# Query, key and value projections by one level of Strassen's scheme, and five waits moved, in a fused attention and feed-forward kernel on eight cores

## The chip, the cores and the metric

The kernel runs on the 8 cores of one Trainium2 chip, each with its own tokens and, for the feed-forward part, its own weights; no core waits for another. A core has five engines with their own instruction streams that meet at semaphores: PE (TensorE, matrix products into eight PSUM banks), DVE (VectorE), ACT (ScalarE), POOL (GpSimd) and SP (which here issues most transfers). The metric is the device time of the slowest core in microseconds. Three runs of the kernel before took 3103.34, 3343.66 and 3423.12 us (median 3343.66); the profiled execution took 3105.08 us.

## What is computed

```
x = x + attention(layernorm(x), Wq, Wk, Wv, Wo, bo, betas, mem, z)
x = x + h2(layernorm(x))     # h1 = x W1^T + b1, h2 = h1 W2^T + b2: no nonlinearity between

q, k, v = split(x Wq^T), split(x Wk^T), split(x Wv^T)       # 4 heads of 256
p = softmax(causal(q k^T));  attn = p v
sq = elu(q) + 1
A_mem = (sq mem) / (sq z + 1e-6)
out = sigmoid(beta) A_mem + (1 - sigmoid(beta)) attn;  out = out Wo^T + bo
```

x is 16 x 2048 x 1024, two sequences of 2048 tokens to a core; h1 has 4096 columns, and each core has its own W1 and W2.

## The kernel before, in words

Every large product is made in bf16 from high and low halves (hi = bf16(a), lo = bf16(a - hi)) as three products, hi hi, hi lo and lo hi, summed in PSUM. So each operand has to be split once: ACT makes the high half, DVE or POOL the low one. A tile of a result is one PSUM bank, 128 x 512.

**Setup** (lines 332 to 543). Since there is nothing between the two feed-forward layers, W1 and W2 are folded into one 1024 x 1024 matrix. It takes 64 steps (n = 0 to 63, two halves of the output of 32 steps each), each one 24 matmuls (L503) on a row block of W1 and of W2 that SP loaded (L341, L345) and ACT and DVE split (L380, L382, L421, L425); `w1f`, `w1hl` are double buffered. Beside them Wq, Wk, Wv are loaded into `wsin` and split into the two halves that lie in `ra` and `rb` for the whole next stage, Wo is split and stored, the layer norm statistics of the first blocks are made (L259), and at n = 34 SP issues the eight loads of x transposed of block 0 (L303). After steps 31 and 63 the eight banks are split into `mst` (L410, L477), ahead of the next step's instructions on ACT and DVE; L513 makes the bias.

**Projections** (L542 to L796). Eight blocks n of 512 tokens. A block has 24 tiles: 8 of q, 8 of k (output features down, tokens across), 8 of v (tokens down). A tile is 24 matmuls at L753: 8 chunks of the contraction by 3 products. Its bank, T % 4, is copied to `qst` as high half by ACT (L620), DVE subtracts for the low half (L670), POOL issues the store (L786, L793). For the q tiles elu + 1 is made too (L625, L679, L682), its product with z is gathered in `zb` (L689, L694), and after tiles 3, 5, 7 and 9 PE makes the memory product of a head, `a_mem` (L724, 12 matmuls, and L731, one in f32) into banks 4, 5 and 6. It waits for `dve_am` of the product before. ACT copies the denominator (L607), and DVE takes its reciprocal (L647) and makes the two results (L653) as the first thing of its next tile. Next to this the layer norm of the next block is made on the k tiles (L225, L229, L237, L242).

**Attention** (L821 to L1128). 320 score tiles in steps s: PE makes the score tile g = s (L1033), ACT copies it to a ring (L922), DVE keeps the running maximum (L984); the exponent is taken (L933, L935) after DVE has subtracted the maximum (L970), DVE makes the low half (L998), POOL sums (L1111), and 24 steps after its scores PE multiplies with v (L1070). The results of a block leave PSUM by L914.

**Tail** (L1134 to L1376). Alternating groups of 8 tiles: W (Wo, L1300) of block n and Y (folded feed-forward, L1320) of block n - 1. The squares for the second layer norm are summed by POOL (L1373), and PE makes the variance with L1338 after tile t = 3.

The order of the work is written out by hand, by the position of each instruction in the engine's loop over steps.

## Time and profile before

| | |
|---|---|
| runs | 3103.34, 3343.66, 3423.12 us |
| profiled execution, time | 3105.08 us |
| its span on the slowest core (5) | 3103.5 us |
| spans of the eight cores | 3094.2 to 3103.5 us |
| PE busy | 2995.9 us, 97% |
| DVE, ACT, POOL busy | 55%, 33%, 30% |
| setup, projections, attention, tail | 371, 1119, 884, 729.5 us |

The span runs from the first to the last instruction; 1.6 us lie around it. The stages follow one another on PE, whose first matmul of each stage marks the borders at 371, 1490 and 2374 us. A busy PE is not PE at its peak: rows give a matmul's duration with its latency (380 ns for 128 x 512), while matmuls of 512 columns follow each other in 216 ns, which the chain of work shows as a sum.

### The profile page before, as it was taken

The page shows a single profiled execution, that of the slowest core. Times are in us where ns is not written, and L with a number is a line of the kernel's source. Part 1 is how long each engine was busy: PE and PEld are TensorE (multiplying, and loading weights), DVE is VectorE, ACT ScalarE, POOL GpSimd, SP SyncE. Part 2 cuts the span into 40 slices and gives each one's busy share as a digit, 9 for nine tenths or more (in the row PEclk, how much of TensorE's full clock was granted, in tenths as well). Part 3 has the DMA queues.
Part 4 walks back from the last instruction along what each step waited for, and adds up shares of the span by engine and source line. Part 5 has one row for each costly group of instructions (what it writes and reads, how often), then busy time and mean ns, then how long its engine had stood idle before and what let it go on. Part 6 is the DMA issues. An engine that isn't in the chain of part 4 may idle for free.

```text
span 3103.5 us, 45085 instructions; the slowest of 8 cores (3094.2 to 3103.5 us)
## 1 busy us (share of the span) xinstructions
PE 2995.9 (97%) x14704; PEld 1459.1 (47%) x14704; DVE 1709.5 (55%) x2540; ACT 1025.2 (33%) x1861; POOL 945.6 (30%) x992
## 2 busy tenths in 40 slices
PE   8989999999999999999999999999998999999998
PEld 3434444444444444444555555555554444444443
DVE  6657564645546364643578777777874433332332
ACT  3434322222212222211466666566653201110110
POOL 0000111112121211122355665665555322222221
PEclk9999999999999999999999999999999999999999
DMA  7877713232231313114322322313233221222101
GB/s 234 232 212 215 222 69 102 70 107 80 97 116 62 112 69 99 68 55 149 109 95 111 105 94 89 123 69 109 96 123 113 99 66 57 75 72 75 46 19 48
DMA packets 102646, 322.91 MB, mean 104 GB/s; under 512 B 14864, under 2 KB 16144, under 8 KB 96016
## 3 DMA queue, kind: packets, MB, share of 16 engines
q1 hardware_dynamic: 73360, 227.73, 22.9%
q0 software_dynamic: 29056, 92.30, 8.3%
q8 instruction: 121, 1.98, 0.3%
q14 instruction: 109, 0.89, 0.1%
HBM read 210.93 MB, written 109.05 MB: 103 GB/s over the span
## 4 chain that ended last, share of the span: by engine, by line
PE 86%; issue 4%; POOL 4%; ACT 2%; DVE 2%; DMA 0%; SPq 0%; ACTq 0%; DVEq 0%; POOLq 0%
PE pb L753 32%; PE pb L1300 10%; PE pb L503 10%; PE pb L1320 9%; PE pb L1033 9%; PE pb L1070 8%; PE pb L724 3%; POOL ssac L1373 2%; POOL mixf L1119 1%; PE pb L1092 1%; PE pb L1050 1%; PE pb L731 1%; ACT sring L935 1%; DVE sring L970 1%; DVE mixf L964 1%
## 5 line engine op out<-in xcount | busy, mean ns | idle before, releaser
L753 PE MATMUL pb<-ln,ra 128*128 128x512 bf16 x2560 | 644.7, 380 | 0.0
L1111 POOL TENSOR_TENSOR psr<-psr,sring 128x512 f32<-128x512 f32 (+3 forms) x288 | 335.6, 1165 | 263.9 <-ACT sring L935 257.4
L670 DVE TENSOR_TENSOR qst<-pb,qst 128x512 bf16<-128x512 f32 x192 | 132.7, 691 | 481.2 <-ACT qst L620 332.6
L753 PEld LDWEIGHTS pb<-ln,ra 128*128 128x128 bf16 x2560 | 251.2, 98 | 311.2 <-issue 21.5
L503 PE MATMUL pb<-w2hl,w1hl 128*128 128x512 bf16 x1536 | 338.9, 384 | 22.1 <-DVE w2hl L425 22.1
L620 ACT CAST qst<-pb 128x512 bf16<-128x512 f32 x192 | 112.6, 586 | 688.5 <-PE pb L753 688.5
L753 PE MATMUL pb<-rb,ln 128*128 128x512 bf16 x1536 | 332.8, 379 | 0.0
L1320 PE MATMUL pb<-ln,rb 128*128 128x512 bf16 x1344 | 303.2, 388 | 0.0
L786 POOL DMA_DIRECT2D qk_s<-qst x128 | 87.8, 686 | 656.1 <-DVE qst L670 656.1
L998 DVE TENSOR_TENSOR pring<-sring,pring 128x512 bf16<-128x512 f32 (+1 forms) x320 | 268.0, 838 | 7.3 <-ACT sring L935 7.1
L933 ACT ACTIVATE pring<-sring 128x512 bf16<-128x512 f32 (+1 forms) x320 | 181.2, 566 | 219.9 <-DVE sring L970 201.3
L503 PEld LDWEIGHTS pb<-w2hl,w1hl 128*128 128x128 bf16 x1536 | 151.7, 99 | 208.5 <-issue 31.9
L984 DVE TENSOR_TENSOR mxr<-pb,mxr 128x512 f32<-128x512 f32 (+3 forms) x288 | 171.8, 597 | 120.1 <-ACT sring L922 116.8
L753 PEld LDWEIGHTS pb<-rb,ln 128*128 128x128 bf16 x1536 | 150.3, 98 | 181.2
L1070 PE MATMUL pb<-pring,rb 128*128 128x512 bf16 (+2 forms) x960 | 208.6, 356 | 20.1 <-ACT mixf L914 11.4
L1320 PEld LDWEIGHTS pb<-ln,rb 128*128 128x128 bf16 x1344 | 134.1, 100 | 174.2 <-issue 24.3
L1070 PE MATMUL pb<-pring,ra 128*128 128x512 bf16 (+2 forms) x960 | 204.6, 350 | 7.8 <-ACT mixf L914 7.2
L1033 PE MATMUL pb<-rb 128*128 128x512 bf16 (+2 forms) x960 | 203.2, 348 | 7.5 <-DVE mxr L984 7.5
L1033 PE MATMUL pb<-ra 128*128 128x512 bf16 (+2 forms) x960 | 199.5, 347 | 6.5 <-DVE mxr L984 6.5
L1243 DVE SCALAR_TENSOR_TENSOR outb<-pb,beT,x 128x512 f32<-128x512 f32 x64 | 47.9, 749 | 265.9 <-PE pb L1320 265.9
L753 PE MATMUL pb<-ln,rb 128*128 128x512 bf16 x512 | 194.0, 379 | 0.0
L970 DVE TENSOR_TENSOR sring<-sring,pb 128x512 f32<-128x512 f32 (+1 forms) x320 | 190.8, 596 | 0.0
(120 smaller groups left out, 3842.3 us busy)
## 6 DMA issues: line engine op xcount, KB each, us to landing
...
qk_s<-qst POOLq DMA_DIRECT2D x128, 256.0 KB, 2.5
...
v_s<-qst POOLq DMA_DIRECT2D x128, 128.0 KB, 2.4
...
```

The lines of the kernel that those rows point to most:

```text
L503: inst = e.matmul(pb[it][:], a_, b_, start=(c == 0 and p == 0), stop=(c == NI - 1 and p == 2))
L670: e.tensor_tensor(qst[T % 4][:, 512:1024], pb[T % 4][:], qst[T % 4][:, 0:512], op=OP.subtract).then_inc(dve_lo, 1)
L753: inst = e.matmul(pb[T % 4][:], st_, mv_, start=(c == 0 and p == 0), stop=(c == NCH - 1 and p == 2))
L933: e.activation(pl(g, 0, c0), sl(g, c0), AF.Exp).then_inc(act_ph, 1)
L970: e.tensor_tensor(sl(g, c0), sl(g, c0), pb[(3, 7)[n % 2]][:, c0:512], op=OP.subtract).then_inc(dve_sub, 1)
L984: e.tensor_tensor(mx[:, c0:512], pb[g % 3][:, c0:512], mx[:, c0:512], op=OP.max).then_inc(dve_mx, 1)
L998: e.tensor_tensor(pl(g, 1, c0), sl(g, c0), pl(g, 0, c0), op=OP.subtract).then_inc(dve_pl, 1)
L1033: inst = e.matmul(pb[g % 3][:, c0:512], reg[:, ko:ko + 128], reg[:, qo + c0:qo + 512], start=(c == 0 and p == 0), stop=(c == 1 and p == 2 ...
L1070: inst = e.matmul(pb[4 + c][:, c0:512], reg[:, vo:vo + 128], pl(g, p % 2, c0), start=(i == 0 and p == 0), stop=(g == LAST[n] and p == 2))
L1111: e.tensor_tensor(ps[:, c0:512], ps[:, c0:512], sl(g, c0), op=OP.add).then_inc(pool_sum, 1)
L1300: inst = e.matmul(bank[:], ra[:, so:so + 128], reg[:, mo:mo + 512], start=(c == 0 and p == 0), stop=(c == NCH - 1 and p == 2))
L1320: inst = e.matmul(bank[:], rb[:, so:so + 128], ln_tile(n, p % 2, c), start=(c == 0 and p == 0), stop=(c == NCH - 1 and p == 2))
```

## The change

**Projections.** Two blocks of 512 tokens are now one pair (4 pairs). Weights and x are cut into quarters, and of a 2 x 2 group of result tiles seven products are made in place of eight. Product k has its own sum of weight quarters (table `A_SUM`) and of x quarters (`B_SUM`), each split into high and low halves, five of seven being real sums and two plain quarters. A tile is now 12 matmuls (4 chunks of the contraction by 3), and a pair has 84 tiles: 8 groups of 7 for q and k, then 28 for v, product by product. The four results of a group are gathered in f32 in SBUF: ACT copies a product to one or two parts at k = 0, 1, 2 (`COPIES`), DVE adds it from PSUM to others (`ADDS`, eight additions in a group), and k = 3, 4, 5, 6 each finish one result, which then is split as before, now with the low half of q and k on POOL. elu + 1 is made from the finished results, its low half on POOL. `a_mem` comes after k = 2 and k = 5 of groups 1 to 4 of a pair, for the head of the group before, and the result pair `amb` has one buffer in place of two.

**Weight sums.** POOL forms the sums (`set_sum`), ACT the high halves (`set_hi`), DVE the low ones (`set_lo`). The v sums and the first two of eight q, k groups are made in setup, the other six during the first pair; all are stored, and from pair 2 on each group is loaded again by SP, as are the v sums in every pair. The x sums of pair 0 are made in setup steps 54 to 63, three in a step, those of the next pair on the v tiles of each pair. Wo's split moves from setup to the second pair. `ra` and `rb` now exist only from the attention on.

**Five waits moved.** (1) `betas` is loaded and its sigmoid made after the first steps, not ahead of them. (2) The splitting of the folded banks after step 31 comes behind the split of step 32's weights, and x's loads are spread one to a step. (3) In attention DVE takes the running maximum first in a step, and subtracts the maximum one step earlier (`LS` = 20 where `LU` = 21 was). (4) PE waits for the two copies of a finished block one by one. (5) In the tail the variance product of blocks 1 to 6 comes after tile 5 in place of tile 3.

```diff
--- before.py
+++ after.py
...
+    PROD = (1, 2, 3, 6, 5, 4, 7)
+    A_SUM = {1: ((0, 0), (1, 1), OP.add), 2: ((1, 0), (1, 1), OP.add),
+             3: ((0, 0), None, None), 6: ((1, 0), (0, 0), OP.subtract),
+             5: ((0, 0), (0, 1), OP.add), 4: ((1, 1), None, None),
+             7: ((0, 1), (1, 1), OP.subtract)}
+    B_SUM = {1: ((0, 0), (1, 1), OP.add), 2: ((0, 0), None, None),
+             3: ((0, 1), (1, 1), OP.subtract), 6: ((0, 0), (0, 1), OP.add),
+             5: ((1, 1), None, None), 4: ((1, 0), (0, 0), OP.subtract),
+             7: ((1, 0), (1, 1), OP.add)}
+
+    COPIES = ((0, 3), (2,), (1,), (), (), (), ())
+    ADDS = ((), ((3, OP.subtract),), ((3, OP.add),), ((3, OP.add),),
+            ((1, OP.add), (0, OP.subtract)), ((2, OP.add), (0, OP.add)),
+            ((0, OP.add),))
+    DONE = (None, None, None, 3, 1, 2, 0)
+    ORDER = (3, 1, 2, 0)
+
...
+    def tile_at(T):
+
+        q = T % 84
+        if q < 56:
+            return q // 28, q // 7 % 4, q % 7
+        return 2, (q - 56) % 4, (q - 56) // 4
+
...
+    def set_sum(e, st, i):
+        v = sum_no(st, i)
+        if v is None:
+            return
+        op = (B_SUM[PROD[i // 4]] if st[0] == "X" else A_SUM[PROD[i]])[2]
+        raw_ready(e, st)
+        if v >= 4:
+            e.wait_ge(dve_cl, lo_of_sum[v - 4])
+        e.tensor_tensor(shaped(st, tmp[v % 4][:]), quarter(st, i, 0),
+                        quarter(st, i, 1), op=op).then_inc(pool_cs, 1)
+
+    def set_src(e, st, i):
+        v = sum_no(st, i)
+        if v is None:
+            raw_ready(e, st)
+            return quarter(st, i, 0)
+        e.wait_ge(pool_cs, v + 1)
+        return shaped(st, tmp[v % 4][:])
+
+    def set_hi(e, st, i):
+        src = set_src(e, st, i)
+        target_free(e, st, i)
+        e.copy(shaped(st, target(st, i, 0)), src).then_inc(act_ch, 1)
+
+    def set_lo(e, st, i):
+        src = set_src(e, st, i)
+        e.wait_ge(act_ch, BASE[st] + i + 1)
+        e.tensor_tensor(shaped(st, target(st, i, 1)), src,
+                        shaped(st, target(st, i, 0)), op=OP.subtract
+                        ).then_inc(dve_cl, 1)
...
+    def items_at(n):
+
+        out = []
+        for st, first in ((("V", 0), 8), (("V", 1), 13), (("V", 2), 18),
+                          (("V", 3), 23), (("W", 0), 28), (("W", 1), 35)):
+            for i in range(7):
+                if n == first + i // 2:
+                    out.append((st, i))
+        for i in range(28):
+            if n == 54 + i // 3:
+                out.append((("X", 0), i))
+        return out
 
...
     def setup_sync(e):
-        e.dma_start(out=betab[:], in_=beta_in.partition_broadcast(128)
-                    ).then_inc(ld_beta, 16)
         for n in range(2 * NI):
             osl, c, s = n // NI, n % NI, n % 2
...
-            k = w_at(n)
-            if k >= 0:
-                if k >= 1:
-                    e.wait_ge(dve_wsl, k)
-                e.dma_start(out=wsin[:], in_=w_r[k // 8][k % 8]
-                            ).then_inc(ld_ws, 16)
+            if n in (6, 12, 17, 22):
+                load_raw(e, ("V", (n - 5) // 5))
+            if n in (27, 34):
+                load_raw(e, ("W", (n - 27) // 7))
             k = x_at(n)
...
-                load_xt(e, 0)
-        load_xt(e, 1)
+            if 24 <= n < 40:
+                load_xt(e, (n - 24) // 8, n % 8)
+        load_raw(e, ("W", 2))
 
     def setup_scalar(e):
-        e.wait_ge(ld_beta, 16)
...
-            if 41 <= n < 57 and n % 2 == 1:
-                ln_hi(e, 0, (n - 41) // 2, ln0)
-            if c == NI - 1:
-                for it in range(8):
-                    g = osl * 8 + it
-                    e.wait_ge(pe_fin, g + 1)
-                    if g >= 8:
-                        e.wait_ge(st_m[it], 16)
-                    e.copy(mst[it][:, 0:512], pb[it][:]).then_inc(act_m, 1)
-                    if osl == 0 and it in (2, 3):
...
+        evict(1)
 
     def setup_vector(e):
...
+            if n == NI:
+                evict(0)
...
             if n == NI:
                 e.wait_ge(ld_const, 16 * 5)
-                for w in range(2):
+                for w in range(4):
                     e.wait_ge(dve_m, w + 1)
-                    stat_pe(e, 0, w, pb[w])
+                    stat_pe(e, w // 2, w % 2, pb[w])
...
-                        in_=wost[:].rearrange("p (a d) -> p a d", a=2)
-                        ).then_inc(st_wo, 16)
+        for n in range(2 * NI):
+            if n == 33:
+                store_m(e, 0)
+            for st, i in items_at(n):
+                set_sum(e, st, i)
+                if i == 6 and st[0] != "X":
+                    store_set(e, st)
         store_m(e, 1)
...
+    def mem_at(T):
+        if T < 0:
+            return None
+        p, q = T // 84, T % 84
+        if 7 <= q < 35 and q % 7 in (2, 5):
+            return 8 * p + 2 * (q // 7 - 1) + (q % 7) // 5
+        return None
+
+
+    RAW_AT = (3, 3, 4, 4, 5, 5, 6)
...
+        for T in range(NTL + 4):
+            p, q = T // 84, T % 84
...
+                if COPIES[k]:
+                    e.wait_ge(pe_qkv, T + 1)
+                for r in COPIES[k]:
...
+                    e.copy(part(T, r)[:], pb[T % 4][:]).then_inc(act_c, 1)
+
+            a = mem_at(T - 2)
+            if a is not None:
...
+                if a >= 1:
+                    e.wait_ge(dve_am, 2 * a)
+                e.activation(denb[:], pb[6][:], AF.Identity,
+                             bias=small[:, 1:2]).then_inc(act_den, 1)
...
+        for T in range(NTL + 4):
+            p, q = T // 84, T % 84
...
+                    if COPIES[k]:
...
+                for r, op in ADDS[k]:
+                    src = (0, 2, 1, 0)[r]
+                    e.wait_ge(act_c, CA[T - step * (k - src)])
...
+                    e.tensor_tensor(part(T, r)[:], part(T, r)[:], pb[T % 4][:],
+                                    op=op).then_inc(dve_c, 1)
+
+            a = mem_at(T - 2)
+            if a is not None:
+                h = a % 8 // 2
+                e.wait_ge(act_den, a + 1)
+                e.reciprocal(denb[:], denb[:]).then_inc(dve_rz, 1)
+                e.wait_ge(dve_rz, a + 1)
+                for c in range(2):
+                    if a >= 1:
+                        e.wait_ge(st_am[c], 16 * a)
+                    e.scalar_tensor_tensor(amb[c][:], pb[4 + c][:],
+                                           gt[:, h:h + 1], denb[:],
+                                           op0=OP.mult, op1=OP.mult
+                                           ).then_inc(dve_am, 1)
...
+            for st, i in raw_items(T, 1) + row_items(T, 5):
+                set_lo(e, st, i)
+            if p + 1 < NP and T < NTL:
+                m = 2 * (p + 1)
+                if q in STAT_AT:
+                    stat_tile(e, 8 * (p + 1) + STAT_AT.index(q))
+                if q in (27, 33):
+                    stat_rs(e, m + (q - 27) // 6)
+                if 33 <= q < 41:
+                    ln_chunk(e, m, q - 33)
+                if 44 <= q < 52:
+                    ln_chunk(e, m + 1, q - 44)
...
-        for n in range(NBLK):
-            lnt = lnr[n % 2]
-            for i in range(24):
-                T = 24 * n + i
-                if i == 0:
...
+        for T in range(NTL):
+            p, q = T // 84, T % 84
+            w, j, k = tile_at(T)
+            bank_free(e, T)
+            g = q // 7
+            if g == 0:
+                e.wait_ge(dve_cl, BASE[("X", p)] + 4 * (k + 1))
+            if w < 2:
+                if p == 0:
+                    e.wait_ge(dve_cl, BASE[("W", g)] + k + 1)
+                elif k == 0:
+                    e.wait_ge(ld_wg[g], 16 * p)
+            elif j == 0:
+                e.wait_ge(ld_vk[k], 16 * (p + 1))
+            for c in range(4):
+                for s_ in range(3):
+                    xo = k * 4096 + c * 512
...
+                    inst = e.matmul(pb[T % 4][:], st_, mv_,
+                                    start=(c == 0 and s_ == 0),
+                                    stop=(c == 3 and s_ == 2))
+            inst.then_inc(pe_qkv, 1)
+            a = mem_at(T)
+            if a is not None:
+                a_mem(a)
...
     def proj_gpsimd(e):
...
+        for T in range(NTL + 4):
...
+                w, h, r = o // 16, o % 16 // 4, ORDER[o % 4]
+                e.wait_ge(act_hi, O + 1)
+                e.tensor_tensor(qs(O, 1), part(T - 1, r)[:], qs(O, 0),
+                                op=OP.subtract).then_inc(pool_lo, 1)
...
+            u = query_at(T - 3)
+            if u is not None:
...
+                e.wait_ge(act_sqh, u + 1)
+                e.tensor_tensor(t[:, 512:1024], sqf[u % 2][:], t[:, 0:512],
+                                op=OP.subtract).then_inc(pool_sql, 1)
...
+            for st, i in raw_items(T, 0) + row_items(T, 2):
+                set_sum(e, st, i)
...
-    LU, LL, LV = 21, 22, 24
+    LS, LU, LL, LV = 20, 21, 22, 24
     STEPS = NG + 30
 
-    BCAST = [max(LAST[n] + 4, LAST[n - 2] + LU + 1 if n >= 2 else 0)
+    BCAST = [max(LAST[n] + 4, LAST[n - 2] + LS + 1 if n >= 2 else 0)
              for n in range(NB)]
...
         for s in range(STEPS):
+            g = s - 1
+            if 0 <= g < NG:
+                (n, i), c0 = TILES[g], col0(g)
+                mx = mxr[n % 2]
+                e.wait_ge(act_s, g + 1)
+                if i == 0:
...
             n = block_at(s - 25)
...
-            g = s - LU
+            g = s - LS
             if 0 <= g < NG:
...
-            g = s - 1
-            if 0 <= g < NG:
-                (n, i), c0 = TILES[g], col0(g)
-                mx = mxr[n % 2]
-                e.wait_ge(act_s, g + 1)
...
-                if i == 0 and n >= 1:
-                    e.wait_ge(act_pv, 2 * n)
-                elif i == 0:
+                if i == 0 and n == 0:
                     e.wait_ge(dve_am, 8 * NBLK)
                 for c in range(2):
+                    if i == 0 and n >= 1:
+                        e.wait_ge(act_pv, 2 * n - 1 + c)
                     for p in range(3):
...
+    def var_at(n, t):
+
+        return t == (3 if n in (0, NBLK - 1) else 5)
...
-                if m >= 0 and t == 4:
+                if m >= 0 and var_at(m, t - 1):
                     e.wait_ge(pe_var, m + 1)
...
-                if m >= 0 and t == 3:
+                if m >= 0 and var_at(m, t):
                     e.wait_ge(pool_ss, 8 * (m + 1))
```

The instruction streams show it at three places.

PE, projections, tiles 3 to 6 of a block before (`L753` one tile's matmuls, `L724` and `L731` a_mem):

```order
L724 MATMUL pb<-sqhl,memhl 128x512 x11
L731 MATMUL pb<-zb,onesf 128x512 [waits dve_t]
L753 MATMUL pb<-ln,ra 128x512 [waits dve_sq]
L753 MATMUL pb<-ln,ra 128x512 x23
L753 MATMUL pb<-ln,ra 128x512 [waits dve_sq]
L753 MATMUL pb<-ln,ra 128x512 x23
L724 MATMUL pb<-sqhl,memhl 128x512 [waits dve_sql,dve_am]
```

The same after (`L1125` a tile, `L1087` and `L1094` a_mem), from the one after k = 2 to the one after k = 5:

```order
L1087 MATMUL pb<-sqhl,memhl 128x512 x11
L1094 MATMUL pb<-zb,onesf 128x512 [waits dve_t]
L1125 MATMUL pb<-xq,wq 128x512 [waits dve_c]
L1125 MATMUL pb<-xq,wq 128x512 x11
L1125 MATMUL pb<-xq,wq 128x512 [waits act_c]
L1125 MATMUL pb<-xq,wq 128x512 x11
L1125 MATMUL pb<-xq,wq 128x512 [waits act_c,dve_c]
L1125 MATMUL pb<-xq,wq 128x512 x11
L1087 MATMUL pb<-sqhl,memhl 128x512 [waits pool_sql,dve_am]
```

Between two memory products lie three tiles of 12 matmuls (four of 12 on the other side) where two of 24 lay.

DVE, the memory product's result in a block of the projections before (`L670` the low half of a tile):

```order
L242 TENSOR_TENSOR ln<-xT,ln 128x512 [waits act_lnh]
L647 RECIPROCAL denb<-denb 128x512 [waits act_den]
L653 SCALAR_TENSOR_TENSOR amb<-pb,gt,denb 128x512 [waits dve_rz,st_am2]
L653 SCALAR_TENSOR_TENSOR amb<-pb,gt,denb 128x512 [waits st_am3]
L670 TENSOR_TENSOR qst<-pb,qst 128x512 [waits act_hi]
```

After, in a later pair, group 2 (`L1002` the additions of k = 2, 3, 4 and 4; then the result of the a_mem after k = 2):

```order
L1002 TENSOR_TENSOR cs<-cs,pb 128x512 [waits pe_qkv,act_c,dve_c] x3
L1002 TENSOR_TENSOR cs<-cs,pb 128x512 [waits act_c,dve_c]
L1009 RECIPROCAL denb<-denb 128x512 [waits act_den]
L1014 SCALAR_TENSOR_TENSOR amb<-pb,gt,denb 128x512 [waits dve_rz,st_am0]
L1014 SCALAR_TENSOR_TENSOR amb<-pb,gt,denb 128x512 [waits st_am1]
```

The reciprocal now stands behind additions that wait for the tile of k = 4 to be finished (`pe_qkv`), the second tile after the memory product.

DVE, two of the last ten setup steps after (`L605`, `L609`, `L623` the fold's three instructions of a step, `L371` low halves of x sums):

```order
L623 SCALAR_TENSOR_TENSOR bacc<-w2f,b1s,bacc 128x512 [waits dve_b1]
L371 TENSOR_TENSOR xq<-tmp,xq 128x512 [waits pool_cs,act_ch] x3
L605 TENSOR_TENSOR w1hl<-w1f,w1hl 128x1024 [waits act_w1h]
L609 TENSOR_TENSOR w2hl<-w2f,w2hl 128x512 [waits act_w2h]
```

Three 512-column subtractions that wait for POOL and ACT stand in each step where, before, at most one of 1024 columns stood that waited for ACT.

## Rows read from the trace of the kernel before

**Rows 1.** Page: head line, span of the slowest core.

```profile
span 3103.5 us, 45085 instructions; the slowest of 8 cores (3094.2 to 3103.5 us)
```

**Rows 2.** Busy time by stage: stretch, its length, each engine's busy us (count), PE clock, DMA.

```profile
0.00:371.00 371.00, 344.54 (x1570) 157.22 (x1571) 233.88 (x302) 149.82 (x195) 17.60 (x32) 0.97 0.78 229
371.00:1490.00 1119.00, 1119.00 (x5167) 514.51 (x5166) 567.91 (x789) 258.53 (x440) 213.85 (x318) 1.00 0.27 89
1490.00:2374.00 884.00, 837.30 (x4866) 477.43 (x4865) 668.60 (x1119) 530.07 (x1087) 521.82 (x446) 0.98 0.28 100
2374.00:3103.50 729.50, 695.05 (x3108) 309.96 (x3106) 239.07 (x330) 86.78 (x139) 192.38 (x197) 0.97 0.20 68
```

**Rows 3.** Chain of work, 850 to 1012 us: start, length, what.

```profile
860.20 82.88 PE pb L753 x384
...
954.34 2.59 PE pb L724 x12
956.92 0.86 PE pb L731 x2
```

**Rows 4.** Groups by line and shape: busy us, mean ns of one, idle before.

```profile
L682 DVE SCALAR_TENSOR_TENSOR sqf<-pb,eb 128x512 f32<-128x512 f32 x64 | 44.2, 691 | 7.7 <-DVE eb L679 0.9
...
L259 DVE BATCH_NORM_STATS2 bst<-xnat 128x6 f32<-128x512 f32 x64 | 41.0, 683 | 27.4 <-DMA xnat<-x 27.4
...
L679 DVE TENSOR_SCALAR eb<-eb 128x512 f32<-128x512 f32 x64 | 26.7, 417 | 0.0
L694 DVE SCALAR_TENSOR_TENSOR zb<-sqf,zT,zb 128x512 f32<-128x512 f32 x32 | 24.0, 751 | 5.9 <-DVE sqf L682 5.9
...
L607 ACT ACTIVATE denb<-pb,small 128x512 f32<-128x512 f32 x32 | 22.0, 687 | 44.4 <-PE pb L731 44.2 <-issue 0.2
```

**Rows 5.** Timeline of DVE, 1000 to 1008 us: start, length, instruction, [idle before].

```profile
1001.04 3.35 DVE L647 RECIPROCAL denb<-denb 128x512 f32<-128x512 f32 x1 [0.87 <-ACT denb L607]
1004.57 1.41 DVE L653 SCALAR_TENSOR_TENSOR amb<-pb,gt,denb 128x512 f32<-128x512 f32 x2 [0.17 <-DVE denb L647]
1006.11 0.69 DVE L670 TENSOR_TENSOR qst<-pb,qst 128x512 bf16<-128x512 f32 x1
1006.72 0.68 DVE L225 TENSOR_TENSOR xT<-xT,mB 128x512 f32<-128x512 f32 x1
```

**Rows 6.** Timeline of PE, 1838 to 1850 us.

```profile
1843.16 2.70 PE L1070 MATMUL pb<-pring,rb 128*128 128x512 bf16 x6 [2.41 <-ACT mixf L914]
```

**Rows 7.** Groups by line and shape, POOL and DVE in attention, DVE in projections.

```profile
L1111 POOL TENSOR_TENSOR psr<-psr,sring 128x512 f32<-128x512 f32 x192 | 257.6, 1342 | 210.8 <-ACT sring L935 207.0 <-POOL psr L1111 0.4
L998 DVE TENSOR_TENSOR pring<-sring,pring 128x512 bf16<-128x512 f32 x224 | 214.8, 959 | 3.3 <-ACT sring L935 3.2
...
L242 DVE TENSOR_TENSOR ln<-xT,ln 128x512 bf16<-128x512 f32 x64 | 43.8, 684 | 0.0
```

**Rows 8.** Timeline of PE, 180 to 215 and 365 to 372 us.

```profile
187.77 17.36 PE L503 MATMUL pb<-w2hl,w1hl 128*128 128x512 bf16 x72 [5.84 <-DVE w2hl L425]
209.93 5.27 PE L503 MATMUL pb<-w2hl,w1hl 128*128 128x512 bf16 x12 [4.80 <-DVE w2hl L425]
...
367.17 3.54 PE L513 MATMUL pb<-onesf,bacc 128*128 128x1 f32 x16 [4.34 <-DVE mst L477]
```

**Rows 9.** Timeline of SP's queue, 189 to 198 us.

```profile
189.54 8.35 SPq L303 DMA_DIRECT2D xT<-xt  x8
```

**Rows 10.** Groups by line: DVE's instructions of a setup step.

```profile
L421 DVE TENSOR_TENSOR w1hl<-w1f,w1hl 128x1024 bf16<-128x1024 f32 x64 | 78.3, 1223 | 109.1 <-ACT w1hl L380 109.1
...
L437 DVE SCALAR_TENSOR_TENSOR bacc<-w2f,b1s,bacc 128x512 f32<-128x512 f32 x62 | 46.2, 745 | 0.0
```

**Rows 11.** PE's waits: us in total, times, longest.

```profile
PE pb L1338 <- POOL ssac L1373: 22.8, 8, 2.9
...
PE pb L1070 <- ACT mixf L914: 18.6, 9, 2.4
PE pb L1033 <- DVE mxr L984: 14.1, 15, 1.5
```

808 lines of the change are left out of this document (502 added, 306 removed).

## The prediction

> **What bounds the kernel now.** I read the page's head first: a span of 3103.5 us on the slowest core [rows 1], in an execution of 3105.1 us. That is 7% below the median of the runs shown (3343.7), and beside the lowest of them (3103.3); the sum is made against 3105.1 and holds for executions like it. The busy times by stage [rows 2] then say which engine to follow: PE is busy for the whole 1119 us of the projections, with the clock at 1.00, and for 93 to 95% of the other stages, with clocks of 0.97 and 0.98. DVE has 51% in the projections, POOL 19%. So the kernel is PE bound, and the projections are PE alone: 384 matmuls follow each other in 82.88 us, 0.216 us each [rows 3], a tile of 24 takes 5.18 us, 192 tiles 995 us of the 1119; 32 memory products of 2.59 + 0.86 = 3.45 us [rows 3] take 110 more. What PE loses outside is in its waits [rows 8, 11].
>
> **Products, on the path.** 336 tiles of 12 matmuls take 336 x 2.59 = 870 us where 192 x 5.18 = 995 stood: **-124**. That is only got if everything else now fits into a tile of 2.59 us. Two things do not.
>
> *The memory product, later pairs.* Banks 4 to 6 are single, so each a_mem waits for `dve_am` of the one before. Before, two tiles (10.4 us) and the product itself lay between starts, 13.8 us; DVE came to its reciprocal at once. Now it is 3.45 + 3 x 2.59 = 11.2 us from the one after k = 2 to the one after k = 5. In DVE's stream the reciprocal stands behind two additions that wait for tile k = 4. Counting from the first product's start: tile 4 ends at 3.45 + 2 x 2.59 = 8.6; two additions at DVE's pace of 0.61 [rows 5] with their semaphores 1.3; reciprocal 3.35, 0.17, results 1.41 [rows 5]: 14.9. PE wanted it at 11.2 and stands for **3.7 us**. From there to the next product are 3.45 + 4 x 2.59 = 13.8 us; ACT makes the denominator (0.69 [rows 4]) only behind the copies of tile k = 0, so the chain is 8.6 + two copies 1.1 + 0.69 + 4.93 + hand-overs 0.2 = 15.5: **1.75 us**. After such a wait PE runs slower for a while: after 2.41 us of waiting six matmuls took 2.70 us, 0.45 each, the lower level of 1.2 GHz instead of 2.4 [rows 6]. In the tail, clock 0.97 over 729.5 us [rows 2] with eight waits of 2.85 us [rows 11] makes 2.7 us a wait; those six matmuls alone lost 1.4. I take 2 for a wait of 3.7 and nothing for one of 1.75. A pair has four of the first and three of the second: 4 x 5.7 + 3 x 1.75 = 28 us, three pairs **+84**. Bounds: 3 x 20 = 60 without any clock loss, and 3 x (4 x 6.4 + 3 x 4.45) = 117 with 2.7 at every wait.
>
> *The first pair* has the weight sums too. DVE in a query group: 8 additions 4.9, four queries of 0.42 + 0.69 + 0.75 [rows 4] 7.4, two results 9.9, seven low halves 4.3, two statistics tiles 2.8 (twice 0.68 [rows 4]) = 29.3 us, and waiting for POOL: its two-input instructions meet 13 of POOL's of 1.34 us. In attention the same kind of DVE instruction beside POOL takes 0.96 us where it takes 0.68 in the projections [rows 7], 0.28 more; for some 13 of them 3.6. That is 33 of PE's 25.0 (7 x 2.59 + 2 x 3.45): 8, and 2 of clock, three times, 7 for the last wait, 3 in each of groups 5 and 6 (additions 4.9, low halves 4.3, layer norm 8.3, POOL 3.6: 21 of 18.1): **+43**. Bounds: 28, as the other pairs, and 65, if the sums' loads, which wait for the set before, hold ACT and so the denominators by some 4 us more in each group.
>
> On the v tiles POOL issues two stores (0.75 each) and makes up to one sum a tile, 2.8 us beside 2.59, for twelve tiles; DVE has at most 2.4. Four banks and lags of two tiles cover that: 0, at most 8. Loads of weight sums (1.8 MB in a group's 18 us) run at DMA shares near 0.27 [rows 2]: 0.
>
> **Setup.** Gone are two waits in the middle, 5.84 and 4.80 us, and one at the end, 4.34 [rows 8]: the first because splitting the banks stood before step 32's weights, the second because eight loads of x held SP's queue for 8.35 us [rows 9], the third because Wo's split stood before the banks. I leave 2 us of them: -13. Their clock goes too: 72 matmuls took 17.36 where 15.5 are due, 12 took 5.27 where 2.6 are [rows 8], and the end some 2.5: -7. `betas` gives 0.4, since the first weights land then. Against it, in steps 54 to 63 DVE has 1.22 + 0.68 + 0.75 [rows 7, 10] and three low halves, 4.5 of a step's 5.18 us, and POOL makes 20 sums of 1.34 in its way and in ACT's, which has to split the next weights: nothing at the least, 27 at the most; I take **+15**, since both chains run within one step and there is one step of reserve. Six weight sets of five sums: +6 (0 to 20). Transfers: a v set loads 1 MB and stores 1.8 MB in five steps, 108 GB/s, beside the fold's 0.79 MB a step, 152, and x, 50: 310, where 229 make a share of 0.78 [rows 2]: +3 (0 to 10). Setup in all: **+3**, between -20 and +35.
>
> **Attention.** The waits are 18.6 us in nine for the copies of a block and 14.1 in fifteen for the running maximum [rows 11]. Waiting for one copy instead of two gives 9 x 0.55 = 5; the maximum in front frees its bank by one instruction of 0.6 in fifteen cases, 9; some clock with them, 6: **-20** (-5 to -40). If the subtraction's broadcast is late, that is the new wait; the spare exponents of ACT cover one step.
>
> **Tail.** The variance product waits 22.8 / 8 = 2.85 us for POOL [rows 11], and two tiles later (10.4 us) POOL is done. Six of eight move, with 2 us of clock each: **-29** (-17 to -34).
>
> Sum: -124 + 84 + 43 + 3 - 20 - 29 = -43: 3105 - 43 = **3062 us**.
>
> **Rivals.**
>
> *The waits cost less.* DVE keeps up in the first pair and no clock is lost at the memory products: -24 for the twelve clock losses of the later pairs, -15 in the first pair, -24 of setup's additions: **2999**. For it: DVE's totals stay below PE's.
>
> *Full gain.* Nothing stands in PE's way: -124 - 20 - 20 - 29: **2912**. Against it the order of DVE's stream, where the reciprocal waits for a tile by its own semaphore.
>
> *Longer clock loss.* Each of the 28 waits costs 2.7 of clock in place of 2 at sixteen: 76 - 32 = +44, **3106**, no change. For it: the tail's eight waits show it [rows 2, 11]; against it, the six matmuls [rows 6].
>
> *The moved waits return elsewhere.* In attention and tail only 10 of 49 come: **3101**.
>
> *POOL against DVE, slower than before.* Place: query groups and setup's last steps. Each POOL instruction with two inputs holds DVE's two-input instructions for its whole length, 1.34, not 0.28 on the mean. Then a query group has 22.2 + 8 x 1.34 + gaps 1.8 + statistics 1.4 = 36.1 us of DVE where 25.0 + 7.5 = 32.5 pass by the forecast: 12 x 3.6 = 43; in the first pair 13 x 1.06 = 14 more, less 3 of idle, four times, 44; x sums +12; weight sets +9. **3170**. It ends above 3105 from a mean delay of about 0.7 us on. For it: both engines want the same thing in almost every tile; against it: 0.28 was measured at a POOL busy share of 59% [rows 2]. The Trainium skill, SBUF — State Buffer, section "SBUF: two separate sides", says that such a pair of instructions takes an exclusive lock and that the later one "fully blocks"; by it this rival's price is each instruction's worst case, and the mean of 0.96 [rows 7] agrees with blocking part of the time.
>
> **How the numbers follow.** Forecast 0.42, less 0.15, full 0.10, clock 0.12, waits return 0.08, POOL 0.13. The range that leaves out the full gain and the upper half of the last is **2970 to 3140**; the unknown costs (60 to 117, 28 to 65, -20 to +35, -5 to -40) fill it. Within 2%, 62 us, no change can be told: 3043 to 3167. Faster: 0.15 + 0.10 and a quarter of the forecast, 0.36; slower: 0.07 of POOL's and 0.03 for what I have not seen, 0.10; same 0.54.
>
> **What would show it.** PE's waits should have a line of L1087 on DVE's L1014 with 28 to 32 entries of 1.7 to 4 us; the projections should last 1122 us, the first pair some 15 us longer than the others, PE's clock there under 1.00. L1338's waits should fall to two. Setup should end near 374 us, with waits of L674 on DVE in its last ten steps. Wrong if L1087 waits little, if tiles (L1125) wait for `dve_c` or `act_c`, if waits on transfers appear, or if DVE's L371 takes over 1.2 us on the mean.

## The result: slower by 2.2%, and where the 73 us lie

The changed kernel took 3167.88, 3173.55 and 3177.87 us, the kernel before 3103.01 and 3103.34: ratio 1.0216, 95% interval 1.0183 to 1.025: slower for certain, though whether by more than 2% the interval leaves open. The forecast was 3062 with a range of 2970 to 3140, so it missed, on the slow side. (In some executions the cores of one half of the chip run at a lower clock; these are left out here and below, and for b1 and e9 the text reads the other half's cores.) The profiled execution took 3177.87 us with a span of 3176.3, 72.8 over [rows 1].

Busy times by stage of the changed kernel (stretch, length, busy us of PE, PE's weight loads, DVE, ACT and POOL with counts, PE clock, DMA share, GB/s), to be read against [rows 2]:

```profile
0.00:405.10 405.10, 353.16 (x1584) 157.83 (x1585) 271.57 (x347) 153.63 (x227) 92.36 (x79) 0.95 0.69 203
405.10:1641.90 1236.80, 1054.22 (x4579) 468.77 (x4579) 841.74 (x1042) 407.77 (x708) 560.10 (x604) 0.93 0.47 159
1641.90:2480.00 838.10, 826.00 (x4866) 471.15 (x4865) 706.32 (x1122) 529.94 (x1087) 549.76 (x452) 0.99 0.30 107
2480.00:3176.30 696.30, 680.76 (x3106) 307.13 (x3103) 239.17 (x330) 86.53 (x139) 192.29 (x196) 0.99 0.21 71
```

| stage | before | after | difference | forecast |
|---|---|---|---|---|
| setup | 371.0 | 405.1 | +34.1 | +3 (-20 to +35) |
| projections | 1119.0 | 1236.8 | +117.8 | +3 |
| attention | 884.0 | 838.1 | -45.9 | -20 (-5 to -40) |
| tail | 729.5 | 696.3 | -33.2 | -29 (-17 to -34) |

In the projections PE had no idle time before. Now it is idle for 182.6 us (1236.8 - 1054.2), and its busy time is longer than the work: 336 tiles x 2.59, 32 memory products x 3.45 and 12 statistics products x 0.89 make 991 us at full clock, 1054 were taken, so 63 went beyond that. Some 7 of them are the latency of the last matmul before each of 45 waits (0.16 us each), the other 56 the clock (0.93). The products saved their 124 us, and some 245 came back. PE's waits in the whole span (total, times, longest):

```profile
PE pb L1087 <- DVE amb L1014: 124.9, 25, 18.3
PE pb L674 <- DVE w2hl L609: 50.8, 12, 10.3
PE pb L463 <- ACT mB L473: 22.5, 3, 14.2
PE pb L1125 <- DVE xq L371: 13.4, 3, 5.4
PE pb L1125 <- DVE sqf L1002: 6.9, 3, 2.3
...
PE pb L463 <- DVE rs L456: 6.8, 3, 5.2
```

The forecast waits are there, and beside them some that no step foresaw. PE in the second pair (start, length, instruction, idle before and its end):

```profile
760.76 12.21 PE L1125 MATMUL pb<-xq,wq 128*128 128x512 bf16 x48 [3.76 <-DVE xq L371]
...
788.87 4.12 PE L1087 MATMUL pb<-sqhl,memhl 128*128 128x512 bf16 x12 [3.94 <-DVE amb L1014]
...
806.09 2.75 PE L1087 MATMUL pb<-sqhl,memhl 128*128 128x512 bf16 x12 [1.88 <-DVE amb L1014]
...
900.36 4.69 PE L1087 MATMUL pb<-sqhl,memhl 128*128 128x512 bf16 x12 [15.13 <-DVE amb L1014]
```

3.94 and 1.88 are the forecast's 3.7 and 1.75, and their 12 matmuls take 4.12 and 2.75: the clock falls after the long kind and not after the short. (A wait of 2.17 us in the third pair was followed by 4.44 us.) Its length hardly matters: after 15.13 us the 12 take 4.69, less than after some waits of 3.94. In the projections the clock took 1.4 to 2.5 us after each of 24 waits of 2.17 us and more before a tile or a memory product, nothing after one of 2.30, and nothing after those of 1.88 and less. But the last wait of the pair is 15.13 (18.3 in the first pair, 14.7 in the third). What DVE does before it:

```profile
880.86 1.29 DVE L438 BATCH_NORM_STATS2 bst<-xnat 128x6 f32<-128x512 f32 x2 [1.53 <-DMA xnat<-x]
...
886.60 1.29 DVE L438 BATCH_NORM_STATS2 bst<-xnat 128x6 f32<-128x512 f32 x2 [2.00 <-DMA xnat<-x]
...
892.38 1.29 DVE L438 BATCH_NORM_STATS2 bst<-xnat 128x6 f32<-128x512 f32 x2 [3.40 <-DMA xnat<-x]
...
895.28 3.35 DVE L1009 RECIPROCAL denb<-denb 128x512 f32<-128x512 f32 x1
```

Four statistics tiles stand on the tiles 28 to 31, `xnat` has one buffer, and each load is issued only when the one before has been read. DVE stands for the loads, and the reciprocal behind them. In all projections DVE stands 26.9 us for `xnat`:

```profile
L438 DVE BATCH_NORM_STATS2 bst<-xnat 128x6 f32<-128x512 f32 x48 | 30.8, 682 | 26.9 <-DMA xnat<-x 26.9
```

The pairs of blocks, in turn:

```profile
405.10:737.30 332.20, 267.11 (x1155) 119.60 (x1155) 233.40 (x298) 116.70 (x207) 167.98 (x171) 0.90 0.43 150
737.30:1043.65 306.35, 263.42 (x1153) 117.93 (x1152) 225.12 (x279) 107.22 (x183) 136.70 (x149) 0.93 0.55 182
1043.65:1353.10 309.45, 264.60 (x1153) 117.53 (x1152) 217.19 (x271) 100.00 (x175) 135.82 (x149) 0.93 0.45 153
1353.10:1641.90 288.80, 259.10 (x1122) 113.71 (x1121) 166.03 (x197) 83.85 (x146) 119.59 (x139) 0.95 0.44 152
```

The forecast's 1122 us with a first pair 15 us longer make 277 us for a later pair. Only the fourth, which prepares no next pair, comes within 12 us of that.

In setup PE stands 32 us in seven waits between 64 and 239 us, each for the split of the fold's next weights, and 8.6 us in the last ten steps. Transfers issued from 100 to 125 us (KB each, median us from issue to landing):

```profile
v_c<-wq POOLq DMA_DIRECT2D x1, 1792.0 KB, 18.6
w1f<-w SPq DMA_DIRECT2D x3, 512.0 KB, 13.3
```

A load of `w1f` needs 4.7 us on the median of the span; in these 25 us, beside the store of a set and the loads of the next, it takes 13.3.

### The profile page after: what moved, and what is told of

Read it like the earlier page. It is cut to its first block, busy times and chain, and to the rows that moved or that the text cites. A ratio compares the mean times of both kernels' runs of the same rounds, so it can differ in the third digit from the quotient of the medians.

```text
span 3176.3 us, 48039 instructions; the slowest of 8 cores (3154.2 to 3176.3 us)
## 1 busy us (share of the span) xinstructions
PE 2914.1 (92%) x14128; PEld 1404.9 (44%) x14128; DVE 2058.8 (65%) x2840; ACT 1177.9 (37%) x2161; POOL 1394.5 (44%) x1328
## 4 chain that ended last, share of the span: by engine, by line
PE 71%; DVE 12%; issue 6%; DMA 5%; POOL 3%; ACT 2%; DVEq 0%; SPq 0%; ACTq 0%; POOLq 0%
PE pb L1125 17%; PE pb L1434 11%; PE pb L1725 10%; PE pb L1705 10%; PE pb L1471 10%; PE pb L674 7%; DVE denb L1009 3%; PE pb L1087 3%; DMA w2f<-w2t 1%; DMA xnat<-x 1%; POOL tmp L352 1%; DMA w1f<-w 1%; DVE cs L1002 1%; PE pb L1451 1%; DVE qst L1050 1%
## 5 line engine op out<-in xcount | busy, mean ns | idle before, releaser
L1125 PE MATMUL pb<-xq,wq 128*128 128x512 bf16 x2688 | 603.3, 385 | 25.9 <-DVE xq L371 13.4
L1512 POOL TENSOR_TENSOR psr<-psr,sring 128x512 f32<-128x512 f32 (+3 forms) x288 | 356.1, 1237 | 200.6 <-ACT sring L1336 189.9
L1125 PEld LDWEIGHTS pb<-xq,wq 128*128 128x128 bf16 x2688 | 266.0, 99 | 363.8 <-issue 66.7
L1399 DVE TENSOR_TENSOR pring<-sring,pring 128x512 bf16<-128x512 f32 (+1 forms) x320 | 315.3, 985 | 0.0
L1149 POOL TENSOR_TENSOR qst<-cs,qst 128x512 bf16<-128x512 f32 x128 | 156.9, 1225 | 324.9 <-ACT qst L951 324.6
L1002 DVE TENSOR_TENSOR cs<-cs,pb 128x512 f32<-128x512 f32 x280 | 185.6, 681 | 175.3 <-PE pb L1125 122.8
L1725 PE MATMUL pb<-ln,rb 128*128 128x512 bf16 x1344 | 295.2, 380 | 0.0
L1125 PE MATMUL pb<-wq,xq 128*128 128x512 bf16 x1344 | 290.7, 379 | 0.0
L1087 PE MATMUL pb<-sqhl,memhl 128*128 128x512 bf16 x384 | 125.0, 494 | 127.4 <-DVE amb L1014 124.9
L1322 ACT COPY sring<-pb 128x512 f32<-128x512 f32 (+1 forms) x320 | 166.9, 522 | 181.1 <-PE pb L1434 79.1
L1125 PEld LDWEIGHTS pb<-wq,xq 128*128 128x128 bf16 x1344 | 131.5, 98 | 158.6
```

The lines of the kernel that those rows point to most:

```text
L1002: e.tensor_tensor(part(T, r)[:], part(T, r)[:], pb[T % 4][:], op=op).then_inc(dve_c, 1)
L1087: inst = e.matmul(pb[4 + c][:], memhl[:, o:o + 128], sqhl[2 * n + k][:, (p % 2) * 512: (p % 2) * 512 + 512], start=(k == 0 and p == 0), st ...
L1125: inst = e.matmul(pb[T % 4][:], st_, mv_, start=(c == 0 and s_ == 0), stop=(c == 3 and s_ == 2))
L1399: e.tensor_tensor(pl(g, 1, c0), sl(g, c0), pl(g, 0, c0), op=OP.subtract).then_inc(dve_pl, 1)
L1512: e.tensor_tensor(ps[:, c0:512], ps[:, c0:512], sl(g, c0), op=OP.add).then_inc(pool_sum, 1)
L1725: inst = e.matmul(bank[:], rb[:, so:so + 128], ln_tile(n, p % 2, c), start=(c == 0 and p == 0), stop=(c == NCH - 1 and p == 2))
```

## Experiments

**b1: attention and tail alone.** Edit: the kernel before with parts (3) to (5) of the moved waits.

> The kernel before with only the moved waits of attention and tail. Theory (they are worth what the changed kernel's stages show, 884 to 838 and 729.5 to 696): -79, to 3025, ratio 0.975. Rival (the forecast: -20 and -29): -49, 3055, ratio 0.984; the rest of the changed kernel's gain in attention would then come from how the projections end.

One run took 3021.8 us beside 3102.7; cores 4 to 7 have spans of 3011.5 to 3020.8. So -81: the two stages' gain is their own, and larger than forecast.

**b2 and b3: all moved waits, no products of sums.**

```diff
-            if n == 34:
-                load_xt(e, 0)
+            if 28 <= n < 36:
+                load_xt(e, 0, [n - 28])
...
+            if n == NI:
+                evict(0)
```

> The kernel before with the moved waits alone, without the products of sums: attention and tail as in b1, in setup the banks split behind step 32's weights, the loads of x one a step from step 28 and betas later. Theory: attention and tail -79, setup's two waits of 5.84 and 4.80 us and their clock of 3 -14: 3103 - 93 = 3010, ratio 0.970. Rival (the waits of setup come back at another step, since its transfers are at 0.78): as b1, 3022, ratio 0.974.

> b2_all_moved_waits once more, on the same chip as e11: 3011, ratio 0.971, as in b2, for the comparison of the two.

b2: 3010.1 to 3013.7 us, ratio 0.9709 (0.969 to 0.9728). b3, on a chip where the kernel before took 3110 to 3119: 3028 us, ratio 0.973 (0.971 to 0.9749). b2 by stage:

```profile
0.00:361.40 361.40, 338.50 (x1538) 155.74 (x1570) 234.37 (x301) 150.17 (x195) 17.23 (x32) 0.99 0.82 234
361.40:1481.00 1119.60, 1114.17 (x5066) 514.69 (x5170) 568.01 (x790) 258.49 (x440) 214.23 (x319) 1.00 0.28 89
```

Setup is 9.6 us shorter, where 14 were expected: the two waits in its middle fell from 5.84 and 4.80 us to 1.01 and 2.99, but the one at its end is 7.16 us where it was 4.34, as Wo's split is still in setup here. This part of the change by itself makes the kernel 2.9% faster than before.

**e1: the memory product's result first.**

```diff
+            a = mem_at(T - 1)
+            if a is not None:
+                h = a % 8 // 2
+                e.wait_ge(act_den, a + 1)
+                e.reciprocal(denb[:], denb[:]).then_inc(dve_rz, 1)
...
             if T < NTL:
                 w, j, k = tile_at(T)
...
-            a = mem_at(T - 2)
-            if a is not None:
-                h = a % 8 // 2
```

> The changed kernel with one thing moved: ACT makes the denominator, and DVE the reciprocal and the two results of a memory product, one tile earlier, and on DVE ahead of the tile's additions. Theory (the order of DVE's stream, as forecast): the 22 waits of L1087 of 1.9 to 6 us, 77 us in all, go; the three of 18.3, 15.1 and 14.7 us stay within 5 us each, as they have another cause (statistics tiles). L1087's waits fall from 125 to about 45, with some 25 us of clock the time falls from 3168 by 100 to about 3070. Rival (DVE is full in the query groups): the waits come back as waits of tiles (L1125) for DVE's additions, and the time falls by less than 30, to 3140 or more.

3143 to 3153 us, ratio 1.0152 (1.0131 to 1.0172): 25 gained of 100. L1087's waits on the results fall to 14.4 us in six, but 58.5 us in 13 stand for POOL's `sqhl` and 39.6 in three at L463 for DVE's `rs` (6.8 in the changed kernel). DVE in the second pair shows a cause:

```profile
824.42 3.35 DVE L994 RECIPROCAL denb<-denb 128x512 f32<-128x512 f32 x1 [0.72 <-ACT denb L958]
833.77 1.41 DVE L999 SCALAR_TENSOR_TENSOR amb<-pb,gt,denb 128x512 f32<-128x512 f32 x2 [6.00 <-DMA am_s<-amb]
```

The results' only buffer was still being stored, since POOL issues that store late; everything behind it on DVE came later. In e1 DVE stood 41.9 us in 22 such waits.

**e4: the same, with the store earlier.** Edit: POOL's store at `mem_at(T - 2)`, first in its tile, instead of `mem_at(T - 3)`, behind the other work.

> e1_memory_result_first with POOL's stores of the two results one tile earlier and ahead of its other work. Theory (in e1 DVE stood before the results for the store of the ones before, 2 to 6 us each, since amb has one buffer and POOL issues the store late): those waits of DVE on am_s go, in pairs 2 and 3 the waits of L1087 on POOL's sqhl of 4.8, 10.0 and 3.7 us go with them, and the time is 25 to 45 us under e1's 3150, near 3115. Rival (the store is not it, POOL's and DVE's streams are simply full): within 10 us of e1.

3098 and 3104 us in two runs, beside 3102 to 3106 in eight of ten runs of the kernel before (the other two 3136 and 3140): some 47 under e1 and 72 under the changed kernel. DVE's waits for the stored results are gone. The waits for `sqhl` in the second pair are 3.3 and 3.5 us; in the first they stay at 8.7 and 9.8. So the store's lateness on the single buffer `amb`, which the change introduced, was the larger part of what e1 missed, 47 of 75 us. The rest is still there: 42.8 us in 13 waits for `sqhl` and 33.4 in three for `rs`.

**e2: statistics tiles apart.**

```diff
-    STAT_AT = (14, 18, 21, 25, 28, 29, 30, 31)
+    STAT_AT = (14, 18, 21, 25, 28, 31, 34, 37)
-            if p + 1 < NP and q in (28, 30, 40, 42):
+            if p + 1 < NP and q in (28, 30, 44, 46):
```

The chunks of the second block move too, four tiles later, behind its statistics.

> The changed kernel with the statistics tiles of the second block of a pair three tiles apart (28, 31, 34, 37) instead of one (28 to 31), and the second block's mean and deviation products at tiles 44 and 46 in place of 40 and 42. Theory (DVE stands in its stream for the loads of xnat, which has one buffer, and the rows are asked for before DVE is done with the first block): the three long waits of L1087 fall from 48 us to some 12, the waits of L463 from 29 to under 5, and with their clock the time falls by 65 to 80, to about 3095. Rival (it is DVE's own work of layer norm that fills it): the work is only spread, long waits go elsewhere, under 25 us gained.

3125 to 3131 us, ratio 1.0079 (1.0064 to 1.0094): 43 gained of 65 to 80. The long waits are gone (L1087's longest is 6.7), its total falls from 124.9 to 93.2 and L463 on mB from 22.5 to 4.7. DVE's own waits for `xnat` fall from 26.9 to 3.6 us, so the loads were a large part of the cause; what spreading DVE's own work gave beside them was not separated. Time fell by less than expected for two reasons. Some 9 us came back as waits of L1125 for ACT (5.4 after 1.5), `wq` (4.2 after 1.9) and `cs` (2.8). And the clock gave nothing back: in the projections, 38.2 us shorter, PE was busy for 1054.5 us, as before the edit, since a long wait that becomes one of 4 to 7 us costs the same clock.

**e5 and e6: v stores away from POOL; x sums away from POOL.** On the v tiles POOL makes a sum and issues two stores a tile. DVE in the changed kernel, and below it POOL at the same time:

```profile
741.90 4.72 DVE L371 TENSOR_TENSOR xq<-tmp,xq 128x512 bf16<-128x512 f32 x1
746.55 0.67 DVE L1002 TENSOR_TENSOR sqf<-sqf,pb 128x512 f32<-128x512 f32 x1
...
741.89 1.53 POOL L352 TENSOR_TENSOR tmp<-xT 128x512 f32<-128x512 f32 x1
743.10 1.67 POOL L1165 DMA_DIRECT2D v_s<-qst  x2
744.27 1.79 POOL L352 TENSOR_TENSOR tmp<-xT 128x512 f32<-128x512 f32 x1
```

A subtraction of 0.68 us that reads two tiles of SBUF takes 4.72, until POOL's second sum ends; L1002, which reads PSUM, never takes over 0.69. Edits: e5 issues the v stores on SP with semaphores of their own; e6 lets DVE make the x sums of the pairs 2 to 4.

> The changed kernel with the stores of the v tiles issued by SP in place of POOL (with semaphores of their own). On the v tiles DVE's low half and POOL's store and sum alternate at 3.8 us a tile where PE takes 2.59, so the x sums end late and PE stands at the start of the next pair. Theory A (POOL's time for two stores of 0.7 is in that cycle): without them the cycle is shorter than PE's tile, the waits of L1125 for adds and for L371 at the start of pairs 2 to 4 (8.8 us a pair with 1.1, 2.3 and 4.3 to 5.4) go, time -30. Theory B (POOL's sums hold DVE's instructions, the stores are beside the point): the waits shrink by less than a third, time -10 or less.

> The changed kernel with the x sums of the pairs 2 to 4 made by DVE in place of POOL. DVE gets 20 instructions of 0.68 a pair more. If POOL's two-input instructions hold DVE's (L371 takes up to 4.7 us beside them, L1002, which reads PSUM, never over 0.69), L371's mean on xq falls from 972 and 1127 ns to about 680, and the waits at the start of pairs 2 to 4 go although DVE has more to do: time -20 to -35. If DVE is only full there, the waits grow with 13.6 us of work a pair more: +10 to +40.

e5 took 3133 to 3142 us, ratio 1.0091 (1.0039 to 1.0142), e6 3138 to 3143, ratio 1.0074 (1.0027 to 1.0122): some 35 gained by either. In both, the waits of L1125 at the start of the pairs 2 to 4 are gone; what is left there is a wait of 1.9 us or less for `sqhl`. The mean of DVE's L371 on `xq`, in the changed kernel:

```profile
L371 DVE TENSOR_TENSOR xq<-tmp,xq 128x512 bf16<-128x512 f32 x60 | 58.3, 972 | 0.0
L371 DVE TENSOR_TENSOR xq<-xT,xq 128x512 bf16<-128x512 f32 x24 | 27.0, 1127 | 0.0
```

and in e5, where POOL's sums are all still there:

```profile
L372 DVE TENSOR_TENSOR xq<-tmp,xq 128x512 bf16<-128x512 f32 x60 | 44.5, 741 | 0.0
L372 DVE TENSOR_TENSOR xq<-xT,xq 128x512 bf16<-128x512 f32 x24 | 16.4, 683 | 0.0
```

In e6 both are at 684. So it is not the sums alone that hold DVE (e5's theory B fell), nor the stores alone: it is sum and store in turn, 3.8 us a tile where PE needs 2.59. The Trainium skill, SBUF — State Buffer, section "SBUF: two separate sides", says that whichever of the two starts first has the shared ports for its whole instruction; by it one instruction of POOL, the sum of 1.53 us, could hold DVE's for 1.5 us (an estimate). The 4.72 measured is three times that, over several instructions of POOL, and it is the measured hold that counts here.

**e3 and e7: setup.** e3 gives the six sets seven steps each and issues each load only when the set before is already split; e7 also cuts each store in four pieces and each load in two.

```diff
-            if n in (6, 12, 17, 22):
+            if n in (6, 14, 21, 28):
```

> The changed kernel with the six weight sets of setup seven steps apart instead of five to seven, each load at SP's step where the set before is already split (14, 21, 28, 35, 42 instead of 12, 17, 22, 27, 34). Theory (SP's queue stands at load_raw until DVE has split the set before, and the fold's own loads come behind it): the waits of L674 of 5.5, 9.1, 5.3, 6.2 and 4.7 us go, setup ends at 371 to 376 instead of 405, the time falls by 27 to 34. Rival (transfers: the sets' loads and stores fill the DMA engines): the waits stay, in other places, under 10 us gained.

> e3_raw_loads_later with each set's store of 1792 KB cut in four pieces, one a step, and each set's load in two halves at two steps. In e3 a load of w1f waited 6 to 7 us for its transfer while a store of 1792 KB took 14.8 us and a load of wraw 12.8. Theory (bursts: the fold's own loads share the DMA engines with a burst, and w1f has only one buffer in reserve): the waits of L674 between 60 and 260 us, some 30 us, fall under 8, setup ends near 375, time -28 against the changed kernel, 3140. Rival (the amount, not the burst): as e3, within 8 us of the changed kernel.

e3: 3170 and 3178 us, ratio 1.0228 (1.0207 to 1.0248), nothing gained: its theory fell. Setup ends at 399.3 us, 6 earlier, and the projections last 7 us longer. SP no longer stands, and PE still waits in the same stretch, since the transfers themselves are late (a load of `w1f` was issued at 78.13 and read at 84.36). e7: 3166 to 3168 us, ratio 1.0148 (1.0001 to 1.0294), only some 5 lower, within what its rival allows. Setup ends at 388.7 us, so cutting the transfers in pieces gave 10.6 of the 34 us that setup had lost. The waits between 60 and 260 us fall from 32 to some 15 us, not under 8. So the burst is one part of the cause and the amount another: from 60 to 250 us the median load of `w1f` took 4.5 us in the kernel before, 7.3 in the changed kernel, and 7.3 in e7 still. The rest of setup's loss stays open. Most of what e7 gained the first pair took back: the projections last 1247 us in place of 1237, with PE waiting 6.8 us for `wq`.

**e8: all of it mended.** Edit: e2, e4, e5 and e7 together; layer norm in setup four steps earlier, x sums two a step from step 50.

> The changed kernel with the mends of e2, e4, e5 and e7 together; in setup also layer norm four steps earlier and the x sums of pair 0 two a step from step 50, where three a step from 54 stood. Theory (each takes away a loss of its own): 3168 less 72 (e4), 43 (e2), 30 (e5), 10 to 20 (setup), plus some 20 for waits that two of them both touch: 3010 to 3050, ratio 0.97 to 0.983. Rival (DVE is full in the query groups: 8 additions 5.5, two results 9.9, four queries 8.6 make 24.0 of PE's 25.0 us there, so each mend only hands the wait on): above 3080, ratio over 0.992.

3045 to 3047 us, ratio 0.9823 (0.9804 to 0.9842). Theory held: faster than before, and yet 35 slower than b2. The first pair takes 325 us, the second 275, the other two 265 each. In the first, DVE is busy for 232 of 325 us and still late:

```profile
514.31 3.35 DVE L1046 RECIPROCAL denb<-denb 128x512 f32<-128x512 f32 x1 [4.64 <-ACT denb L1010]
```

**e9, e10, e11: what is left in the first pair.** Each edit stands on the one before, e9 on e8: e9 takes ACT's and DVE's halves of the sets one tile each behind POOL's sums, puts the first block's statistics on tiles 2 to 8 and Wo's split in the last pair; e10 adds a relu on ACT and so takes one of DVE's three instructions of a query; e11 works on the sets two tiles earlier.

> e8_all_mended with: in the first pair ACT's high halves of the weight sets one tile behind POOL's sums and DVE's low halves one behind ACT's (both in the tile of the sum before), the four statistics tiles of a pair's first block on tiles 2 to 8 in place of 14 to 25, Wo's split in the last pair in place of the second. Theory (in e8's first pair DVE is busy for 182 of 253 us and still late: ACT waits in its stream for POOL's sum, the denominator of the memory product stands behind that, and DVE waits for it): of the waits for sqhl and rs in groups 1 to 4 of the first pair, 37 us and some 8 of clock, 30 go, and of those in pairs 2 and 3, 26 us, 15 go with their clock: 3046 - 55 = 2990, ratio 0.965, under the moved waits alone (3011). Rival (the first pair is bound by DVE's and POOL's total or the sets' loads): under 15 gained, over 3030.

> e9_streams_apart with elu + 1 as min(exp, 1) + relu, the relu made by ACT into a buffer of its own: of DVE's three instructions for a query L1025's goes, with its hand-over 0.67 us, four to a query group. If DVE's load of some 24 of 25.0 us in the query groups is what is left there, the waits for sqhl fall below 1 us each and the time by 15 to 25 below e9; if the chain through ACT and POOL is (a query passes ACT twice and POOL once), they stay and the time moves by less than 5.

> e10_relu_on_act with the work on the first pair's weight sets two tiles earlier in each group (1, 1, 2, 2, 3, 3, 4 in place of 3, 3, 4, 4, 5, 5, 6). Theory (in e10 DVE is three tiles behind PE in the first pair and a set's low halves are due three tiles later, so PE stands 32 us in nine waits for DVE's L375 of wq): these fall under 10 us, with 5 to 8 of clock, time 3008 - 28 = 2980, ratio 0.960, under the moved waits alone. Rival (the first pair is bound by the streams' length, not by where the sets stand): the waits turn into waits for sqhl or additions, within 8 us of e10.

e9: 3032 and 3059 us; in the profiled run cores 4 to 7 span 3020 to 3033. With the lower run 13 gained of 55, and two runs 26 us apart give no ratio. The waits for `rs`, 34.7 us in e8, are gone and those for `sqhl` fall from 46.3 to 37.0 us, none over 4.4, but 36.3 us in ten, where 8.4 stood, are now for `wq`: the theory's mechanism was right and the gain handed on. e10: 3007 to 3012 us, ratio 0.9696 (0.9679 to 0.9712), some 20 lower, as expected where DVE's load decides; but the waits for `sqhl` are still 28.7 us in 13, up to 5.7 each, where under 1 each was expected, so neither of the two readings is shown whole. e11: 3019 to 3024 beside 3110 to 3119, ratio 0.9711 (0.9697 to 0.9726): the waits for `wq` are gone and 49.2 us stand for `sqhl`, 15.5 for additions. Its rival held. On the same chip b3 had 0.973, with overlapping intervals: the best version with the products and the moved waits alone can't be told apart.

**n1: the weight sets' work itself.** Edit: e10 without the sets 2 to 7.

> e10_relu_on_act without the weight sets 2 to 7 (their loads, sums, halves and stores are left out, groups 2 to 7 use the sums of groups 0 and 1). Theory (the sets' work on three engines is what makes e10's first pair longer, 311 us against 264 for the second): the first pair takes 264 to 270, the time falls by 42 to 50, to about 2963. Rival (something else of the first pair, as the first loads of x or what setup leaves behind): it falls by less than 20.

This leaves out work that the result needs, so it only measures what that work costs. One run took 2968.4 us, 40 under e10. The first pair in e10 and, in the second row, in n1:

```profile
379.60:690.90 311.30, 266.18 (x1133) 118.48 (x1156) 236.03 (x287) 127.59 (x227) 157.23 (x153) 0.92 0.48 163
```

```profile
385.60:651.50 265.90, 251.84 (x1132) 115.41 (x1155) 198.40 (x246) 104.84 (x185) 112.96 (x117) 0.98 0.44 129
```

266 us in place of 311, as the second pair (264 in e10, 270 in n1). Where the sets stand (e9, e11) matters little; that they are made beside the first pair costs 40 to 45.

## Why the prediction was wrong, step by step

- *Products, -124.* Right: without waits a tile takes 2.59 us, and the v tiles run through at 72.5 us for 28.
- *Memory product, later pairs, +84.* The waits were right to 0.25 us (3.94 and 1.88 for 3.7 and 1.75), from the order of DVE's stream. In the fourth pair seven of them are 21.4 us where 20.1 were forecast, and the clock after the longer ones took 1.4 to 2.5 us where 2 were.
- *The first pair, +43*, of it 28 as in the others and 15 for the weight sets. Its waits of L1087 are 41.7 us, of which 14 come from the statistics tiles (18.3 where 3.9 are usual); the 27 left are some 10 less than the forecast's 37. But the sets' price of 15 was too low: the first pair is 26 us longer than the second (14 us more at L463, 11 at L1087), and in the mended kernel n1 shows 45 for it. So this term is too high and the sets' share in it too low, and the two partly cancel.
- **The step that failed: layer norm's share in the projections.** The forecast counted DVE's *time* for statistics tiles (2.8 us a group) and chunks (8.3), not what the *instruction waits for*. The trace of before had the row: L259 stood 27.4 us for `xnat` [rows 4]. There it was covered by tiles of 5.18 us; at 2.59, four in a row with one buffer are not. It made 36 us of excess in the three long waits of L1087 and 29 at L463, 22.5 of them for copies of the rows that wait for the first block's chunks, 6.8 for DVE's `rs`. No price was put on it in the later pairs. DVE itself stood no longer for `xnat` than before, 26.9 us in the projections; what was missing was the cover. e2 gives 43 us of time back.
- **A second: v tiles, "0, at most 8".** Each engine was weighed alone, 2.8 us of POOL and 2.4 of DVE on 2.59. Together they are a cycle of 3.8, and PE stood 22.5 us in eight waits at the start of three pairs. e5 and e6 each give 35. The rival *POOL against DVE* had the right pair of engines and its number, 3170, is near the result, but by luck, as its place was another: L371's mean is 0.97 to 1.13, under the 1.2 set as its sign, and the sum was filled by other things.
- **A third: the clock.** 2 us at each of 16 waits, 32, were forecast; 63 went, 7 of them latency. The price of a wait was right; what was wrong is their number: 24 waits before a memory product or a tile were followed by slower matmuls, and three before statistics products.
- *Setup, +3, between -20 and +35.* At its upper bound. Of the waits that were to leave, the first in the middle and the one at the end are gone or under 1 us. The second, 4.80 us, is not: in the same place, 72 matmuls behind the middle, 4.71 us stand still (part of the 32 below), and their cause was not separated. In b2 2.99 stand there. And the last steps cost 8.6 us of waits of the 15 taken. The terms "six weight sets", +6 (0 to 20), and "transfers", +3 (0 to 10), were mis-sized: 32 us of waits. The second was worked out from a mean rate, 310 GB/s against 229 at share 0.78 [rows 2]. That rate never came: from 60 to 250 us 236 GB/s were moved, 222 before, and `w1f`, with one load in reserve, landed after 7.3 us in place of 4.5.
- *Attention, -20, and tail, -29.* The mechanisms were right, the first too small. All 32.7 us of the waits of [rows 11] went (after: 0.8 and 0.2), not 14: waiting for one copy of two left nothing of 2.07 a block, where 0.55 were credited, and PE's busy time fell by 11 with the clock. Tail: 19 us of idle time and 14 of clock.
- Sum: 36 + 29 for statistics and rows, 22.5 and 3.4 in front of tiles, 31 of clock and latency, 31 in setup, less 26 + 4 more gain in attention and tail and 10 in the first pair's own waits make some 113; the miss was 3178 - 3062 = 116.

The forecast's own signs show it: waits of L1125 for additions and waits on transfers (DVE's, for `xnat`) were named as what would make it wrong, and both came.
